# Fused patch embedding, attention and FFN: the down product moved behind the next image's scores

## Chip, cores and metric

One core of one Trainium2 chip. The metric is the device time of one execution in microseconds (us).

## What is computed

The reference, cut to what matters (64 images, 3 x 224 x 224 pixels, 77 text tokens each, width 256):

```python
h = patches(x) @ W_embed + b_embed + pos_embed        # 196 tokens of 256
h = concatenate([h, txt], axis=1)                     # 273 tokens
x = layernorm(h)
q, k, v = x @ Wq.T, x @ Wk.T, x @ Wv.T
y = softmax(q @ k.T) @ v + x
h = h + y / norm(y)
z = layernorm(h)
hid = silu(z @ wg.T) * (z @ wu.T)                     # hidden width 768, int8-valued weights
h = h + hid @ wd.T                                    # the "down" product
```

## The kernel before

Everything is float32. A product on TensorE is made of float32r parts: each operand is split into a high part (written by ScalarE as a rounding copy) and a low part (source minus high, by VectorE from PSUM or by GpSimd from SBUF), and two or three part products are added up in one PSUM bank. All engines run one instruction stream each, in an order written out by hand, and meet through semaphores.

The work is a pipeline over images with one **slot** for each. The slot of image n makes the attention of n, the FFN of image m = n - 1, and the embedding and projection of image n + 1. Slots come in pairs (the pixels of two images are transposed together) and in quads: of the 273 tokens of an image 256 are two full tiles, and the 17 left over of four images are gathered into one tile of 68 rows ("rem", the shared rows). j = 0 to 3 counts the images in a quad. Odd slots are j = 1 and 3, even ones j = 0 and 2. The loop runs 14 bodies of four slots (j = 3, 0, 1, 2); the other slots are written out before and after it. In the slot j = 3 the attention, norm and statistics of the shared rows are done too; in the slot j = 0 the FFN is 324 columns wide instead of 256.

On TensorE an odd slot runs: `scores(n, 0)`, `transpose_z` of image m, `scores(n, 1)`, `scores(n, 2)`, then `gate` and `up` products of six hidden chunks c = 0 to 5 between `transpose_probs`, `embed(1)`, `weigh`, `attend`, `transpose_x` of image n + 1; at its end `gates(5)`, `ups(5)`, `fills(1)` (transposes of pixels), `project` of image n + 1 (12 products), `fills(2)`, and `down` (24 products, two tiles of tokens by six chunks by two parts; 36 where the shared rows are included). An even slot is alike, with `embed(0)` (18 products of 392 columns) ahead of `project`.

Three hand-overs matter here.

- `fill(1)` waits until the low part of the first x tile is written (`tp_split`), `project` until both are, `transpose_x(.., 1)` and `embed(0)` of an even slot until the low part of `fill(5)` is. Those are subtractions of VectorE at line L1239, in the order of its stream.
- `scores(n, 0)` waits for `proj_split`: both halves of the projection must have been rounded by ScalarE and subtracted by VectorE (`projection_lo`). On VectorE these two stand behind `add_normed` (L1300, which waits for the norm `rnorm` that GpSimd makes from ScalarE's sums of squares) and `h2_statistics`.
- A hidden chunk goes through `tanh` (ScalarE), `gate` and `times_up` (VectorE), `hidden_hi` (ScalarE), `hid_lo` (GpSimd) before `down` can read it. `hid_split` counts that.

The FFN uses three PSUM banks `fb[0..2]` in turn; the down product writes `fb[0]` (shared rows `fb[1]`), and `finish` on VectorE adds it to h.

After the last slot the FFN of image 63 runs alone: twelve products over the three banks, then 36 down products, one tile of tokens after the other, `finish` (512 columns) and `finish_rem`.

Of the kernel before, what the change touches and what calls it, by code (L numbers as in the profile page):

```python
# [17 lines left out]
def fusion_layer(nc, x, txt, w_embed, b_embed, pos_embed, wq, wk, wv, w_gate, w_up, w_down, out):  # L18
# [83 lines left out]
    class Slot:  # L102


        def __init__(self, kind, k, j, quad):
# [6 lines left out]
            self.ff = kind != FIRST  # L112
            self.ahead = kind != END
# [34 lines left out]
    with ExitStack() as ctx:  # L148
# [89 lines left out]
        EMB = ab[2]  # L238

# [68 lines left out]
        downed_rem = sem("downed_rem")  # L308
        finished = sem("finished")
# [24 lines left out]
        def _(sp):  # L334
# [17 lines left out]
            sp.sem_inc(stored_rem, 16 * QUAD)  # L352
            sp.dma_start(wstage[0][:, 0:DC * dim].rearrange("p (c d) -> p c d", c=DC),
# [78 lines left out]
            for par in range(2):  # L432
                sp.wait_ge(stored[par], 16 * pairs)
# [3 lines left out]
        def _(pool):  # L437
# [61 lines left out]
            def normalise_z_rem():  # L499
                nc.gpsimd.tensor_scalar(z_rem[:, :], h2_rem, rstd[1][0:RROWS, T:T + 1],  # L500
                                        shift[1][0:RROWS, T:T + 1], ALU.mult, ALU.add).then_inc(normed_rem[1], 1)

# [43 lines left out]
            def odd_slot(s):  # L546
# [17 lines left out]
                low(2)  # L564
                gather_u_rem(n, s.j)
                if s.last_j:
                    low(3)
# [4 lines left out]
                low(5)  # L572
# [3 lines left out]
                if s.last_j:  # L576
                    normalise_z_rem()
# [6 lines left out]
            def even_slot(s):  # L584
# [20 lines left out]
                low(5)  # L605
                if s.ahead:
                    x_lo(n + 1, s.m_par, 0)
                inverse_std_and_shift(1, n, False, 0)
                for t in range(T):
                    normalise_z(s.par, t)  # L610
                if s.ahead:
                    x_lo(n + 1, s.m_par, 1)
# [6 lines left out]
        def _(pe):  # L619
# [154 lines left out]
            def up(m, c, ff_cols, rem_before, general):  # L774
                bank = fb[(2 * c + 1) % 3]
                if c == 0:
                    if rem_before is not None:
# [19 lines left out]
            def down(m, last, general):  # L797
                pe.wait_ge(hid_done, HC * m + HC - 1)
                for t in range(T):
                    done = down_tile(fb[0][:, t * dim:(t + 1) * dim], t * P, P, m, general)  # L800
                done.then_inc(downed, 1)
                if last:
                    down_tile(fb[1][0:RROWS, 0:dim], MAIN, RROWS, m, general).then_inc(downed_rem, 1)
# [42 lines left out]
            def odd_slot(s, general):  # L846
# [49 lines left out]
                gates(5)  # L896
                ups(5)
# [5 lines left out]
                if s.ff:  # L903
                    down(m, False, general)

            def even_slot(s, general):
# [14 lines left out]
                scores(n, 0)  # L921
                scores(n, 1)
# [3 lines left out]
                scores(n, 2)  # L926
# [26 lines left out]
                gates(5)  # L953
                ups(5)
# [11 lines left out]
                if s.ff:  # L966
                    down(m, s.m_last, general)

            def pipeline(general):
# [5 lines left out]
                end = Slot(END, pairs, QUAD - 1, quads - 1).end  # L975
                for f in range(DC):
                    transpose_z(images - 1, True, quads - 1, f, end + f, (end + f) % 2)
                pe.wait_ge(tp_split, end + 2)
                for c in range(HC):
                    gate(images - 1, c, FF_WIDE, general)  # L980
                    up(images - 1, c, FF_WIDE, None, general)
                down(images - 1, True, general)
# [10 lines left out]
        def _(act):  # L993
# [59 lines left out]

            def x_part(n, par, t):
# [14 lines left out]
            def tanh(m, c, ff_cols):  # L1069
# [3 lines left out]
                nc.scalar.activation(th[c % 2][:, 0:ff_cols], fb[(2 * c) % 3][:, 0:ff_cols], ACT.Tanh,  # L1073
# [37 lines left out]
            def odd_slot(s):  # L1111
# [9 lines left out]

                for f in range(DC):
                    tokens_hi(zT[0], f, s.ff_cols, s.use(f"z{f}"), s.bank(f"z{f}"))
                for t in range(T + 1):
                    exponentials(n, t)
# [29 lines left out]
                tanhs(5)  # L1155
                high(4)
                high(5)
# [4 lines left out]
                if s.refill:  # L1162
                    fill_hi(1, s.use("fill1"), s.bank("fill1"))
# [4 lines left out]
                if s.refill:  # L1168
                    fill_hi(2, s.use("fill2"), s.bank("fill2"))

            def even_slot(s):
# [10 lines left out]
                if s.refill:  # L1182
                    move_pixels(k + 1, 2)
                if s.ff:
                    for f in range(DC):
                        tokens_hi(zT[0], f, s.ff_cols, s.use(f"z{f}"), s.bank(f"z{f}"))
                for t in range(T + 1):
                    exponentials(n, t)
# [25 lines left out]
                tanhs(5)  # L1214
                if s.ahead:
                    x_tokens_hi(0, s.next_j, s.use("x0"), s.bank("x0"))
                    x_part(n + 1, s.m_par, 1)
                    x_tokens_hi(1, s.next_j, s.use("x1"), s.bank("x1"))
                high(4)
                high(5)  # L1220
                if s.refill:
                    embedding_out(0, k + 1)
                if s.ahead:
                    projection_hi(n + 1, 0)
                    projection_hi(n + 1, 1)

# [4 lines left out]
            for c in range(HC):  # L1231
                tanh(images - 1, c, FF_WIDE)
# [3 lines left out]
        def _(dve):  # L1236
# [88 lines left out]

            def h_statistics(n, par, use, texts, rem, quad):
# [22 lines left out]
            def gate(m, c, ff_cols):  # L1349
# [246 lines left out]
```

## Time and profile before

| | |
|---|---|
| time, median of 3 runs | 1636.45 us (1636.32 to 1636.51) |
| profiled execution | 1634.26 us, its span 1632.5 us |
| granted TensorE clock, mean | 0.989 |
| busy: TensorE, VectorE, ScalarE, GpSimd | 95%, 70%, 58%, 49% |
| DMA | 46 GB/s mean |
| one loop body (four images) | 97.1 us: the `rstd` of the shared rows starts at 637.06 us and, two bodies on, at 831.22 us |

The records of TensorE overlap: a product is shown with its whole duration (0.28 us for 256 columns), and the next one starts 0.12 us later. So the time that a stretch of products takes is read from start to start, and a wait shows as a start that comes late.

### The profile page before, as it was taken

The page shows a single profiled execution, that of the slowest core. Times are in us where ns is not written, and L with a number is a line of the kernel's source. Part 1 is how long each engine was busy: PE and PEld are TensorE (multiplying, and loading weights), DVE is VectorE, ACT ScalarE, POOL GpSimd, SP SyncE. Part 2 cuts the span into 40 slices and gives each one's busy share as a digit, 9 for nine tenths or more (in the row PEclk, how much of TensorE's full clock was granted, in tenths as well). Part 3 has the DMA queues.
Part 4 walks back from the last instruction along what each step waited for, and adds up shares of the span by engine and source line. Part 5 has one row for each costly group of instructions (what it writes and reads, how often), then busy time and mean ns, then how long its engine had stood idle before and what let it go on. Part 6 is the DMA issues. An engine that isn't in the chain of part 4 may idle for free.

```text
span 1632.5 us, 40257 instructions
## 1 busy us (share of the span) xinstructions
PE 1552.0 (95%) x11985; PEld 1507.3 (92%) x11985; DVE 1142.6 (70%) x3047; ACT 945.2 (58%) x2717; POOL 800.7 (49%) x1588
## 2 busy tenths in 40 slices
PE   5699999999999999999999999999999999999986
PEld 4599999999999999999999999999999999999985
DVE  3676776777677777676777677677667777767674
ACT  3465565665556566565566556566556656556552
POOL 1244545554544554554564454555454455454453
PEclk9799999999999999999999999999999999999998
DMA  6110212111121211112111021211112121111000
GB/s 167 44 44 20 52 47 59 49 46 35 26 59 48 57 44 39 35 40 59 48 49 50 14 56 46 57 50 46 29 33 59 48 56 45 35 39 41 29 18 15
DMA packets 44159, 74.78 MB, mean 46 GB/s; under 512 B 7060, under 2 KB 41176, under 8 KB 41432
## 3 DMA queue, kind: packets, MB, share of 16 engines
q1 hardware_dynamic: 44120, 74.28, 17.2%
q8 instruction: 21, 0.34, 0.1%
q14 instruction: 18, 0.15, 0.0%
HBM read 47.85 MB, written 17.89 MB: 40 GB/s over the span
## 4 chain that ended last, share of the span: by engine, by line
PE 74%; DVE 8%; issue 7%; POOL 7%; ACT 3%; DMA 1%; POOLq 0%; DVEq 0%; ACTq 0%; SPq 0%
PE attention L621 11%; PE attention L622 11%; PE attention L623 11%; PE feed_forward L759 10%; PE feed_forward L760 9%; PE transposing L626 8%; PE feed_forward L791 5%; PE feed_forward L794 5%; PE transposing L645 3%; POOL rstd L475 2%; POOL hid_T_lo L535 1%; DVE bn L1309 1%; POOL one_over_norm L531 1%; DVE feed_forward_parts L1359 1%; ACT z_norm L1046 1%
## 5 line engine op out<-in xcount | busy, mean ns | idle before, releaser
L535 POOL TENSOR_TENSOR hid_T_lo<-feed_forward_parts,hid_T_hi 128x256 fp32r<-128x256 f32 (+1 forms) x384 | 297.5, 782 | 120.9 <-ACT hid_T_hi L996 117.9
L1351 DVE SCALAR_TENSOR_TENSOR feed_forward_parts<-feed_forward_parts,feed_forward 128x256 f32<-128x256 f32 (+1 forms) x384 | 166.9, 435 | 99.9 <-ACT feed_forward_parts L1073 96.2
L759 PE MATMUL feed_forward<-z_T_hi,w_up_T_hi 128*128 128x256 f32 (+1 forms) x768 | 227.3, 314 | 5.7 <-DVE feed_forward_parts L1351 4.9
L1359 DVE TENSOR_TENSOR feed_forward_parts<-feed_forward_parts,feed_forward 128x256 f32<-128x256 f32 (+1 forms) x384 | 165.0, 430 | 91.4 <-PE feed_forward L760 80.0
L791 PE MATMUL feed_forward<-w_down_T_hi,hid_T_hi 128*128 128x256 f32 (+1 forms) x864 | 215.2, 288 | 12.6 <-POOL hid_T_lo L535 12.6
L759 PE MATMUL feed_forward<-z_T_hi,w_gate_T_hi 128*128 128x256 f32 (+1 forms) x768 | 218.2, 302 | 1.2 <-DVE z_T_lo L1239 1.2
L996 ACT ACTIVATE hid_T_hi<-feed_forward_parts 128x256 fp32r<-128x256 f32 (+1 forms) x384 | 164.6, 429 | 80.6 <-DVE feed_forward_parts L1359 80.5
L794 PE MATMUL feed_forward<-w_down_T_hi,hid_T_lo 128*128 128x256 f32 (+1 forms) x864 | 210.5, 282 | 0.0
L760 PE MATMUL feed_forward<-z_T_lo,w_up_T_hi 128*128 128x256 f32 (+1 forms) x768 | 207.8, 289 | 0.0
L760 PE MATMUL feed_forward<-z_T_lo,w_gate_T_hi 128*128 128x256 f32 (+1 forms) x768 | 207.8, 289 | 0.0
L470 POOL TENSOR_TENSOR minus_mean<-mean_var,minus_one 128x2 f32<-128x2 f32 (+1 forms) x128 | 24.9, 194 | 371.1 <-DVE mean_var L1319 239.9
L1073 ACT ACTIVATE feed_forward_parts<-feed_forward 128x256 f32<-128x256 f32 (+1 forms) x384 | 150.3, 392 | 48.9 <-PE feed_forward L760 44.6
L791 PEld LDWEIGHTS feed_forward<-w_down_T_hi,hid_T_hi 128*128 128x128 f32 (+1 forms) x864 | 160.0, 185 | 16.5 <-POOL hid_T_lo L535 16.5
L996 ACT ACTIVATE z_T_hi<-transposing 128x256 fp32r<-128x256 f32 (+1 forms) x128 | 44.1, 396 | 220.1 <-PE transposing L626 220.0
L794 PEld LDWEIGHTS feed_forward<-w_down_T_hi,hid_T_lo 128*128 128x128 f32 (+1 forms) x864 | 159.8, 185 | 0.0
L759 PEld LDWEIGHTS feed_forward<-z_T_hi,w_up_T_hi 128*128 128x128 f32 x768 | 145.5, 189 | 13.0 <-DVE feed_forward_parts L1351 12.8
L759 PEld LDWEIGHTS feed_forward<-z_T_hi,w_gate_T_hi 128*128 128x128 f32 x768 | 145.2, 189 | 1.5 <-DVE z_T_lo L1239 1.4
L760 PEld LDWEIGHTS feed_forward<-z_T_lo,w_up_T_hi 128*128 128x128 f32 x768 | 146.2, 190 | 0.0
L760 PEld LDWEIGHTS feed_forward<-z_T_lo,w_gate_T_hi 128*128 128x128 f32 x768 | 145.5, 189 | 0.0
L621 PE MATMUL attention<-patches_T_hi,w_embed_hi 128*128 128x392 f32 x384 | 136.8, 356 | 1.2 <-DVE patches_T_lo L1239 1.2
L622 PE MATMUL attention<-patches_T_hi,w_embed_lo 128*128 128x392 f32 x384 | 132.0, 344 | 0.0
L623 PE MATMUL attention<-patches_T_lo,w_embed_hi 128*128 128x392 f32 x384 | 131.3, 342 | 0.0
(153 smaller groups left out, 4795.4 us busy)
## 6 DMA issues: line engine op xcount, KB each, us to landing
raw_pixels<-in_x SPq DMA_DIRECT2D x32, 1176.0 KB
out_h<-result SPq DMA_DIRECT2D x64, 256.0 KB, 2.1
x_rem_stacked<-x_split_rem_hi SPq DMA_DIRECT2D x128, 32.0 KB, 1.9
h<-in_txt SPq DMA_DIRECT2D x64, 60.0 KB, 1.7
x_rem_stacked<-x_split_rem_lo SPq DMA_DIRECT2D x64, 32.0 KB, 2.2
h_rem_next<-in_txt SPq DMA_DIRECT2D x64, 17.0 KB
result<-x_norm_rem_next SPq DMA_DIRECT2D x16, 68.0 KB
h_rem<-h_rem_next SPq DMA_DIRECT2D x16, 68.0 KB
```

The lines of the kernel that those rows point to most:

```text
L535: nc.gpsimd.tensor_tensor(hidT[1][:, c, 0:ff_cols], hid[HID(m_par, c)][:, 0:ff_cols], hidT[0][:, c, 0:ff_cols].bitcast(F32), ALU.subtract) ...
L621: nc.tensor.matmul(dst, left[0], right[0], start=start, stop=False)
L622: nc.tensor.matmul(dst, left[1], right[0], start=False, stop=False)
L623: return nc.tensor.matmul(dst, left[0], right[1], start=False, stop=stop)
L759: nc.tensor.matmul(dst, weights[0], right[0], start=start, stop=False)
L760: return nc.tensor.matmul(dst, weights[0], right[1], start=False, stop=stop)
L791: nc.tensor.matmul(dst, hi, wdT[0][:, c, :], start=c == 0, stop=False)
L794: done = nc.tensor.matmul(dst, lo, wdT[0][:, c, :], start=False, stop=c == HC - 1)
L996: nc.scalar.activation(dst, src, ACT.Copy).then_inc(signal, 1)
L1073: nc.scalar.activation(th[c % 2][:, 0:ff_cols], fb[(2 * c) % 3][:, 0:ff_cols], ACT.Tanh, scale=0.5 * INT_SCALE).then_inc(tanh_done, 1)
L1351: nc.vector.scalar_tensor_tensor(ga[c % 2][:, 0:ff_cols], th[c % 2][:, 0:ff_cols], 1.0, fb[(2 * c) % 3][:, 0:ff_cols], ALU.add, ALU.mult). ...
L1359: nc.vector.tensor_tensor(hid[HID(m_par, c)][:, 0:ff_cols], ga[c % 2][:, 0:ff_cols], fb[(2 * c + 1) % 3][:, 0:ff_cols], ALU.mult).then_inc ...
```

## The change

The `down` product of image m leaves the end of slot m + 1. It is made in the following slot, behind the three `scores` of that slot: the first tile of tokens ahead of `transpose_z`, the second behind it, into `fb[2]` in place of `fb[0]`; shared rows in the slot j = 1, after both. `gates(5)` and `ups(5)`, which stood ahead of the projection, now stand at the very end of the slot. VectorE, ScalarE and GpSimd follow: `finish` stands behind `tokens_lo` of z, the parts of chunk 5 behind `projection_lo`/`projection_hi`, `low(5)` behind `normalise_z`. In odd slots `fills(1)` moves ahead of `h2_statistics` on VectorE. On ScalarE the exponentials go ahead of `tokens_hi` of z.

For the shared rows: `normalise_z_rem` goes from GpSimd to ScalarE, and the layernorm statistics of the next quad's rows from the slot j = 3 to the end of the slot j = 2 (`next_rem_statistics`); GpSimd's `low(2)` goes behind `gather_u_rem` in the slot j = 3.

For the last image: the gate and up products go round five banks (`LAST`: three attention banks and two transposing banks), and the down products go chunk by chunk over three banks (`last_down`), with two additions of 256 columns in place of one of 512.

```diff
@@ gate (TensorE)
                 if c == 0:
                     if above_zero(m):
+                        pe.wait_ge(hid_done, HC * m - 1)
+                elif c == 1:
+                    if above_zero(m):
                         pe.wait_ge(finished, m)
-                elif c > 1:
+                else:
                     pe.wait_ge(hid_done, HC * m + c - 1)
@@ down (TensorE)
-            def down(m, last, general):
-                pe.wait_ge(hid_done, HC * m + HC - 1)
-                for t in range(T):
-                    done = down_tile(fb[0][:, t * dim:(t + 1) * dim], t * P, P, m, general)
-                done.then_inc(downed, 1)
+            def last_product(m, k, weights, done_sem, general):
+                c = k // 2
+                if k >= len(LAST):
+                    freed, before = divmod(k - len(LAST), 2)
+                    pe.wait_ge(hid_done if before else gated, HC * m + freed + 1)
+                for d in range(DC):
+                    done = mm_int(LAST[k % len(LAST)][:, 0:FF_WIDE], ...)
+                done.then_inc(done_sem, 1)
+            def last_down(m, general):
+                dsts = ((fb[0][:, 0:dim], 0, P), (fb[1][:, 0:dim], P, P), (fb[2][0:RROWS, 0:dim], MAIN, RROWS))
+                for c in range(HC):
+                    pe.wait_ge(hid_split, HC * m + c + 1)
+                    for i, (dst, at, rows) in enumerate(dsts):
+                        ...
+            def down(m, t, general):
+                if t == 0:
+                    pe.wait_ge(hid_done, HC * m + HC)
+                done = down_tile(fb[2][:, t * dim:(t + 1) * dim], t * P, P, m, general)
+                if t == T - 1:
+                    done.then_inc(downed, 1)
@@ odd_slot (TensorE)
-                scores(n, 0)
+                for t in range(T):
+                    scores(n, t)
+                if s.ahead:
+                    pe.wait_ge(emb_out, DC * k + 1)
+                scores(n, T)
+                if s.down:
+                    down(m - 1, 0, general)
                 for f in range(DC):
                     transpose_z(m, False, 0, f, s.use(f"z{f}"), s.bank(f"z{f}"))
-                scores(n, 1)
-                if s.ahead:
-                    pe.wait_ge(emb_out, DC * k + 1)
-                scores(n, 2)
+                if s.down:
+                    down(m - 1, 1, general)
+                if s.down_rem:
+                    down_rem(m - 1, general)
...
-                gates(5)
-                ups(5)
                 fills(1)
                 if s.ahead:
                     project(n + 1, 0, ...)
                     project(n + 1, 1, ...)
                 fills(2)
-                if s.ff:
-                    down(m, False, general)
+                gates(5)
+                ups(5)
@@ even_slot (TensorE)
                 if s.ahead:
                     transpose_x(n + 1, ..., 0, ...)
-                gates(5)
-                ups(5)
                 if s.ahead:
                     transpose_x(n + 1, ..., 1, ...)
@@ odd_slot (VectorE)
-                gates(5)
-                add_normed(n, s.par, 0)
-                ups(5)
-                add_normed(n, s.par, 1)
+                for t in range(T):
+                    add_normed(n, s.par, t)
                 if s.last_j:
                     add_normed_rem()
+                fills(1)
                 h2_statistics(n, s.par, s.last_j, s.quad)
                 if s.ahead:
                     projection_lo(n + 1, 0)
-                fills(1)
-                if s.ahead:
                     projection_lo(n + 1, 1)
                 fills(2)
-                if s.ff:
-                    finish(m, s.m_par, 16 * (k - 1))
+                gates(5)
+                ups(5)
@@ odd_slot (GpSimd)
-                low(5)
                 inverse_std_and_shift(1, n, s.last_j, s.quad)
                 for t in range(T):
                     normalise_z(s.par, t)
-                if s.last_j:
-                    normalise_z_rem()
+                low(5)
@@ ScalarE
+            def normalise_z_rem(n):
+                act.wait_ge(shifted[1], n + 1)
+                nc.scalar.activation(z_rem[:, :], h2_rem, ACT.Identity, bias=shift[1][0:RROWS, T:T + 1],
+                                     scale=rstd[1][0:RROWS, T:T + 1]).then_inc(normed_rem[1], 1)
```

## Rows read from the trace of the kernel before

**Rows 1.** The page: busy time of each engine, share of the span, instructions.

```profile
PE 1552.0 (95%) x11985; PEld 1507.3 (92%) x11985; DVE 1142.6 (70%) x3047; ACT 945.2 (58%) x2717; POOL 800.7 (49%) x1588
```

**Rows 2.** The waits of TensorE over the span: total us, times, longest.

```profile
PE feed_forward L791 <- POOL hid_T_lo L535: 12.6, 19, 1.5
PE transposing L626 <- POOL z_norm_rem L500: 10.0, 14, 0.7
```

**Rows 3.** Timeline of TensorE, slot of image j = 1: start, duration.

```profile
873.28 0.28 PE L759 MATMUL feed_forward<-z_T_hi,w_gate_T_hi 128*128 128x256 f32 x1
...
876.62 0.39 PE L621 MATMUL attention<-x_T,w_qk_hi 128*128 128x274 f32 x1
...
878.49 0.36 PE L791 MATMUL feed_forward<-w_down_T_hi,hid_T_hi 128*128 128x256 f32 x1
...
881.39 0.29 PE L621 MATMUL attention<-x_T,xw_T_hi 128*128 128x274 f32 x1
```

**Rows 4.** Timeline of VectorE, the same slot.

```profile
875.41 0.42 DVE L1239 TENSOR_TENSOR x_T<-transposing,x_T 128x256 fp32r<-128x256 f32 x1
...
876.07 0.42 DVE L1239 TENSOR_TENSOR x_T<-transposing,x_T 128x256 fp32r<-128x256 f32 x1
...
880.37 0.43 DVE L1239 TENSOR_TENSOR xw_T_lo<-attention,xw_T_hi 128x273 fp32r<-128x273 f32 x1
```

**Rows 5.** Timeline of TensorE, slot of image j = 3.

```profile
821.93 0.28 PE L759 MATMUL feed_forward<-z_T_hi,w_gate_T_hi 128*128 128x256 f32 x1
...
826.23 0.37 PE L621 MATMUL attention<-x_T,w_qk_hi 128*128 128x274 f32 x1
...
832.00 0.40 PE L621 MATMUL attention<-x_T,xw_T_hi 128*128 128x274 f32 x1
...
836.47 0.40 PE L759 MATMUL feed_forward<-z_T_hi,w_gate_T_hi 128*128 128x324 f32 x1
```

**Rows 6.** Timeline of VectorE, the same slot.

```profile
825.35 0.47 DVE L1294 SCALAR_TENSOR_TENSOR h_mid<-attention,one_over_denominator_rem,result 68x256 f32<-68x256 f32 x1
...
827.33 0.95 DVE L1300 SCALAR_TENSOR_TENSOR h_mid<-y,one_over_norm,h 128x256 f32<-128x256 f32 x1 [0.24 <-POOL one_over_norm L531]
...
831.51 0.43 DVE L1239 TENSOR_TENSOR xw_T_lo<-attention,xw_T_hi 128x273 fp32r<-128x273 f32 x1
```

**Rows 7.** Timeline of TensorE, slot of image j = 2.

```profile
797.26 0.28 PE L759 MATMUL feed_forward<-z_T_hi,w_up_T_hi 128*128 128x256 f32 x1
...
799.03 0.42 PE L621 MATMUL attention<-patches_T_hi,w_embed_hi 128*128 128x392 f32 x1
...
803.86 0.28 PE L791 MATMUL feed_forward<-w_down_T_hi,hid_T_hi 128*128 128x256 f32 x1
```

**Rows 8.** Timeline of VectorE, the same slot.

```profile
797.86 0.50 DVE L1239 TENSOR_TENSOR patches_T_lo<-transposing,patches_T_hi 128x336 fp32r<-128x336 f32 x1
...
804.49 0.44 DVE L1239 TENSOR_TENSOR xw_T_lo<-attention,xw_T_hi 128x273 fp32r<-128x273 f32 x1 [0.31 <-ACT xw_T_hi L996]
```

**Rows 9.** Groups of VectorE by line: busy us, mean ns.

```profile
L1313 DVE BATCH_NORM_STATS2 bn<-h_rem_next 68x6 f32<-68x256 f32 x16 | 6.5, 406 | 0.0
```

**Rows 10.** Timeline of TensorE, the last image j = 2.

```profile
1577.50 0.40 PE L621 MATMUL attention<-x_T,w_qk_hi 128*128 128x274 f32 x1 [2.51 <-DVE x_T L1239]
...
1583.50 0.29 PE L621 MATMUL attention<-x_T,xw_T_hi 128*128 128x274 f32 x1
```

**Rows 11.** Stretch of it: busy time by engine, granted clock, DMA share, GB/s.

```profile
1580.00:1582.00 2.00, 2.00 (x12) 2.00 (x11) 0.30 (x1) 0.00 (x0) 1.79 (x4) 0.50 0.00 0
```

**Rows 12.** Timeline of the end, four rows of three engines.

```profile
1615.00 0.42 ACT L1073 ACTIVATE feed_forward_parts<-feed_forward 128x324 f32<-128x324 f32 x1
...
1616.90 0.42 ACT L1073 ACTIVATE feed_forward_parts<-feed_forward 128x324 f32<-128x324 f32 x1
...
1623.65 0.39 PE L791 MATMUL feed_forward<-w_down_T_hi,hid_T_hi 128*128 128x256 f32 x1 [1.36 <-POOL hid_T_lo L535]
...
1626.99 0.42 DVE L1374 SCALAR_TENSOR_TENSOR result<-feed_forward,h_mid 68x256 f32<-68x256 f32 x1 [0.63 <-PE feed_forward L794]
```

More of the change, by code:

```diff
@@ L112, in __init__ @@
             self.ff = kind != FIRST
+            self.down = kind not in (FIRST, SECOND)
+            self.down_rem = self.down and j == 1
             self.ahead = kind != END
@@ L352, in _ @@
             sp.sem_inc(stored_rem, 16 * QUAD)
+            for par in range(2):
+                sp.sem_inc(stored[par], 16)
             sp.dma_start(wstage[0][:, 0:DC * dim].rearrange("p (c d) -> p c d", c=DC),
@@ L563, in odd_slot @@
                 low(1)
-                low(2)
+                if not s.last_j:
+                    low(2)
                 gather_u_rem(n, s.j)
                 if s.last_j:
+                    low(2)
                     low(3)
@@ L919, in fills @@
                         fill(j, k + 1, s.use(f"fill{j}"), s.bank(f"fill{j}"))
-                scores(n, 0)
-                scores(n, 1)
+                for t in range(T + 1):
+                    scores(n, t)
+                if s.down:
+                    down(m - 1, 0, general)
                 if s.ff:
@@ L925, in even_slot @@
                         transpose_z(m, s.m_last, s.quad - 1, f, s.use(f"z{f}"), s.bank(f"z{f}"))
-                scores(n, 2)
+                if s.down:
+                    down(m - 1, 1, general)
                 if s.ahead:
@@ L1067, in weighed_hi, with tanh @@
                 hi_part(uT[:, 0, f, :], ab[f][:, 0:tokens], weighted, DC * n + f + 1, u_hi)
-            def tanh(m, c, ff_cols):
+            def tanh(m, c, ff_cols, bank=None):
                 if above_zero(HC * m + c - 1):
@@ L1120, in high @@
                         hidden_hi(m, s.m_par, c, s.ff_cols)
+                for t in range(T + 1):
+                    exponentials(n, t)
                 for f in range(DC):
                     tokens_hi(zT[0], f, s.ff_cols, s.use(f"z{f}"), s.bank(f"z{f}"))
[L1124 to L1125 removed]
                 tanhs(0)
@@ L1183, in even_slot @@
                     move_pixels(k + 1, 2)
+                for t in range(T + 1):
+                    exponentials(n, t)
                 if s.ff:
@@ L1431, in fills @@
                         fill_lo(j, s.his(f"fill{j}"), s.bank(f"fill{j}"))
-                maxima(n, 0)
+                for t in range(T + 1):
+                    maxima(n, t)
                 for f in range(DC):
                     tokens_lo(zT, f, s.ff_cols, s.his(f"z{f}"), s.bank(f"z{f}"))
-                maxima(n, 1)
-                maxima(n, 2)
+                if s.down:
+                    finish(m - 1, s.par, 16 * (k - 1))
+                if s.down_rem:
+                    finish_rem(s.quad - 1)
                 gates(0)
@@ L1474, in odd_slot @@
                     projection_lo(n + 1, 0)
-                fills(1)
-                if s.ahead:
                     projection_lo(n + 1, 1)
                 fills(2)
-                if s.ff:
-                    finish(m, s.m_par, 16 * (k - 1))
+                gates(5)
+                ups(5)
             def even_slot(s):
@@ L1495, in fills @@
                         fill_lo(j, s.his(f"fill{j}"), s.bank(f"fill{j}"))
-                maxima(n, 0)
-                maxima(n, 1)
+                for t in range(T + 1):
+                    maxima(n, t)
                 if s.ff:
@@ L1501, in even_slot @@
                         tokens_lo(zT, f, s.ff_cols, s.his(f"z{f}"), s.bank(f"z{f}"))
-                maxima(n, 2)
+                if s.down:
+                    finish(m - 1, s.par, 16 * k)
                 if s.kind == FIRST:
@@ L1535, in even_slot @@
                 ups(4)
-                gates(5)
                 if s.ahead:
                     x_tokens_lo(0, s.next_j, s.next_quad, s.his("x0"), s.bank("x0"))
-                add_normed(n, s.par, 0)
-                ups(5)
-                add_normed(n, s.par, 1)
+                for t in range(T):
+                    add_normed(n, s.par, t)
                 if s.ahead:
@@ L1544, in even_slot @@
                 h2_statistics(n, s.par, False, 0)
+                if s.j == 2 and s.ahead and s.kind != EVEN_LAST:
+                    next_rem_statistics(s.quad + 1)
                 if s.ahead:
@@ L1547, in even_slot @@
                     projection_lo(n + 1, 1)
-                if s.ff:
-                    finish(m, s.m_par, 16 * (k - 1))
-                if s.m_last:
-                    finish_rem(s.quad - 1)
+                gates(5)
+                ups(5)
             def slot(s):
```

105 lines of the change are left out of this document (65 added, 40 removed).

## The prediction

> **What bounds the kernel.** I read the page first: TensorE is busy for 95% of the span [rows 1], and its clock is granted in full but for the start and the end. So the time is TensorE's stream plus its waits, and a change that removes no product can gain only waits. The view of its waits shows what those are: 12.6 us at `down` for the last hidden low part and 10.0 us at `transpose_z` for GpSimd's shared rows [rows 2]. Both occur in the slot j = 3. The change takes aim at them. But the idle time of that view is short of the truth, as the records overlap, so I then read the timeline from start to start. Beyond the start and the end, a loop body of 97.1 us holds some 4.6 us in which TensorE's starts come late; that is the most that the change could win there, 14 x 4.6 = 64 us.
>
> The question is what the moved work was covering. `gates(5)`, `ups(5)` and `down` were not only work, they were cover: while TensorE made them, VectorE got through its part of the hand-over to `project` and to `scores`. A down product of 24 takes 2.90 us, so 0.12 each, and the eight products of `gates(5)` and `ups(5)` take 0.95 us [rows 3]. After the change neither the 0.95 us stands ahead of `project`, nor the 2.90 us between `project` and `scores(0)`; there only the 0.95 us is left.
>
> **Slot j = 1.** The products after `attend` start at 873.28, `project` at 876.62 [rows 3]. VectorE writes the low parts of x at 875.41 and 876.07, ending 875.83 and 876.49 [rows 4]: `project` starts 0.13 behind the second. Nothing ahead of these two subtractions changes (they follow the tanh and gate of chunk 4, and these follow the squares of y, which follow `attend`). So `project` still starts at 876.62, though the 0.95 us of work has left the stretch ahead of it. TensorE waits first at `fill(1)`, which needs the first of them, then at `project`. Behind `project`, before: 1.87 us to the start of `down` (12 products, four pixel transposes), 2.90 us of `down`, `scores(0)` at 881.39 [rows 3]. After: 1.87 + 0.08 + 0.95, that is TensorE at `scores(0)` at 879.5. But VectorE's second `projection_lo` starts at 880.37 and ends at 880.80 [rows 4]. In its stream the gate and product of chunk 5 go from ahead of it to behind it (two times about 0.33, start to start), nothing else changes but the order. So it ends at about 880.1, and `scores(0)` starts there: a wait of 0.6. In all `scores(0)` comes 881.39 - 880.12 = 1.27 earlier, but 2.90 us of down product are still to be made: +1.63 us. Against it stands 0.2 that I estimate for the transposes of the embedding in the next slot, which now have a down tile as cover; **+1.4**.
>
> **Slot j = 3.** Here VectorE's chain is longest. From the products after `attend` at 821.93, the shared rows' y comes at 825.35, the first `add_normed` at 827.33 (it waits for the norm; this one takes 0.95 us), the second `projection_lo` at 831.51, ending 831.94, and `scores(0)` starts at 832.00 [rows 5, 6]. That is 10.07 us, of which the change takes off only the product of chunk 5 (0.33), so 9.8. TensorE's own work in this stretch is now: four products each of gate 4 and up 4 with the transposes of x between (1.5), the shared rows' attend (0.8), `fill(1)` (0.4), `project` and `fill(2)` (1.85), `gates(5)`, `ups(5)` (1.0), and it waits some 1.1 ahead of `project` for the shared y: it is at `scores(0)` 6.9 us after 821.93. It then waits for 2.9 us. Before, the 2.90 us of `down` filled that hole. So `scores(0)` starts 0.27 earlier and has 2.90 of work left behind: +2.63. Gained: the wait of `transpose_z`, 10.0 us in 14 times by the waits [rows 2], 0.9 with the late start behind it; 0.2 at the embedding; and 0.4 since the statistics of the shared rows (0.41 for the first of two instructions [rows 9]) leave VectorE's queue ahead of chunk 2 and `weighed_lo`. **+1.1**. The 12.6 us at `down` [rows 2] is no gain of its own: behind it `scores(0)` waits for `projection_lo` anyway.
>
> **Even slots.** Before, `gates(5)` and `ups(5)` stood between the two transposes of x and ahead of `embed(0)`. `embed(0)`, and the second transpose, need the low part of `fill(5)`, which VectorE starts at 797.86, ends at 798.36 [rows 8], behind the additions that wait for `attend`. After the change TensorE is there 0.48 + 0.36 + 0.08 = 0.9 us after 797.26 [rows 7], so at 798.2 for `embed`, at 797.9 for the second transpose; that one starts at 798.45. Wait 0.5, in both even slots: **+0.5** each. `scores(0)`: `down` started at 803.86 when `project` was all issued [rows 7]; the second `projection_lo` ends at 804.93 [rows 8], 1.07 later, plus 0.06 for the semaphore. The cover is 0.95, or 1.19 in the slot j = 0 with its 324 columns: **+0.2** in j = 2, nothing in j = 0. The statistics added to VectorE in j = 2 (0.4 + 0.2) lie in its wait for `project` and cost nothing; without that cover 0.6.
>
> **The hand-over behind down.** `gate(1)` now waits for `finish` (0.69 us on VectorE, from 0.28 after the last down product's slot ends), with `gate(0)`, `up(0)` as cover: 0.1 in odd slots. `up(0)` in j = 1 waits for `finish_rem` (0.42), covered by `gate(0)` alone: 0.3. Chunk 5's low part arrives on GpSimd 2.2 us after `scores(0)` starts; the down tile reads it 3.5 us after: covered, at 1 us less of cover it would still be. SP: the store waits for the later `finish`, and the move of the denominators is queued behind it, but is read only near the end of the slot; the text load stands ahead of it. Nothing.
>
> **Sum of a body:** 1.1 + (0.5 + 0.3) + (1.4) + (0.5 + 0.2 + 0.1) = 4.1 us; 14 bodies 57.4. Outside: one more slot of each kind, the last two without fills: 1.4 + 0.8, 1.1, 0.8, 1.3, 0.8 = 6.2.
>
> **The last image.** ScalarE starts a tanh at 1615.00 and the next at 1616.90 [rows 12]: 1.9 us per chunk. In its stream the tanh of c + 1 stands behind `hidden_hi` of c, which waits for VectorE's product, which waits for the tanh of c. That ring is 1.9 us whatever the banks: five banks gain nothing. The order of the down products does gain. Behind the last low part TensorE starts at 1623.65 [rows 12], and before had 26 of the 36 products left, after 6: 20 x 0.12 = 2.4 less; the result's last addition starts at 1626.99 [rows 12] and after has three additions close behind each other, so 2.1 less. **-2.1**. That `down` of image 62 is now partly made behind z, I take at nothing.
>
> **The clock.** It stands at 0.50 in a stretch of the last slot j = 2 [rows 11], that is at 1.2 GHz. Before it, TensorE had waited 2.51 us [rows 10]. From `project` to `scores` that slot took 6.0 us where j = 1 took 4.77 with a fill of 0.25 in it [rows 3, 10]: 1.5 lost. The new hole of the 15 slots j = 3 is of that size. None of the shorter waits in the body lowered the clock. Bounds: nothing, and 15 x 1.6 = 24; I take 1.0 each, 15. The Trainium skill's page "TensorE: Matmul & The Clock Gate", section "HAM oscillation - how this bites in real kernels", tells of a kernel whose array waits in each pass of a loop and then runs a part of each pass at half clock. By that rule the term would be the upper bound, 24; the trace agrees once, in rows 10 and 11.
>
> **Total:** 1634.3 (the profiled execution; span 1632.5 and 1.8 around it) + 57.4 + 6.2 - 2.1 + 15 = 1710.8. The median of the runs is 2.2 above that execution, so 1713; I say 1712.
>
> **Rivals.**
> Case A, the forecast, with the clock falling in most slots j = 3: 1685 to 1735, chance 0.50.
> Case B, the holes open but the clock holds: 1712 - 15 = 1697, with holes a third smaller 1675; chance 0.25. For it: every hole of the body so far left the clock alone. Against: none of them was that long.
> Case C, the clock falls behind the hole of every slot j = 3 and costs its whole 1.6, and VectorE's longer `add_normed` (0.95 against the half of it elsewhere) hits j = 1 too: 1697 + 24 + 14 x 0.5 = 1728; it lies in the range, chance 0.08. For it speaks that the one such hole of the trace had this effect. (The rule of the clock page of the Trainium skill named above would end here.)
> Case D, the loss is small: VectorE, rid of `finish` and chunk 5 ahead of the projection, reaches `projection_lo` about 1.5 us earlier in both odd slots. Then the body loses about 1: 1650. Chance 0.07. Against it stand rows 4 and 6, where nothing ahead of it is taken away but 0.3 to 0.7 us. If the chain were shorter still, no change: 0.02.
> Case E, faster. One mechanism: if in j = 3 VectorE had its `projection_lo` within 6.9 us of the end of `attend`, the hole would be shut, and the waits that the change goes for would be all gain: 14 x (0.9 + 0.8 + 0.5 + 0.4 + 0.4 + 0.4) = 48, and 2 at the end: 1586. It decides at 6.9 us against 9.8 that I work out; for it speaks only that I may misread which wait holds the norm. Chance 0.08.
>
> The measurement tells 0.2% (3 us) from no change. Slower: A, B, C and D, 0.90; same 0.02; faster 0.08. The range takes A, B and C with the bounds of the clock and of the holes: 1668 to 1736.
>
> **What would show it.** In the new profile: VectorE's share falls by some 3 points with TensorE's; among TensorE's waits a large one at `scores` for `xw_T_lo` (about 2.9 us in each j = 3, 0.6 in j = 1), one at `fill` and `project` for `x_T`, and in even slots for `patches_T_lo`; none left for `z_norm_rem` or, at `down`, for `hid_T_lo`; a body of about 101 to 102 us; clock dips behind j = 3. At the end a tanh every 1.9 us still. I am wrong if `scores(0)` of j = 3 starts less than 8 us behind the end of `attend`, or if a body stays at 97 us.

## The result and the profile after

The changed kernel takes 1728.36 us (median, 1727.81 to 1729.40), the kernel before 1636.38 us beside it on the same chip: a ratio of 1.0563 [1.0545, 1.0581], **92 us slower**. The forecast was 1712 in a range of 1668 to 1736. All ratios here leave out executions more than 1.5% above the fastest of the same kernel; only experiment 2 had such, three of its six.

The page of the kernel after (busy us, share of the span, instructions). The products are the same 11985, in 5.8% more span, so every share but the idle one falls, TensorE's from 95% [rows 1] to 92%:

```profile
span 1726.9 us, 40402 instructions
PE 1585.2 (92%) x11985; PEld 1534.1 (89%) x11985; DVE 1177.1 (68%) x3048; ACT 967.9 (56%) x2733; POOL 793.7 (46%) x1572
```

TensorE's busy time grew by 33 us, though no product was added. Most of that is products at the lower clock: in experiment 6, where the loop ran at the full clock, the same 11985 products are busy for 1564.7 us. Its waits after (total us, times, longest):

```profile
PE attention L622 <- DVE xw_T_lo L1287: 45.8, 31, 2.7
PE transposing L646 <- DVE x_T L1287: 16.1, 16, 1.2
...
PE attention L622 <- DVE h_mid L1342: 10.3, 15, 0.7
PE attention L622 <- DVE x_T L1287: 8.0, 15, 3.4
PE transposing L627 <- DVE patches_T_lo L1287: 7.8, 31, 0.7
```

The wait for the shared rows' z (10.0 us, [rows 2]) is gone, and that of `down` for hidden low parts nearly so (12.6 before; 0.4 left, and 1.1 in the last image). In their place stands the wait of `scores` for the projection's low part, 45.8 us, up to 2.7 at a time, and behind it the small ones at `fill`, `project` and `transpose_x`.

**Slot j = 3**, TensorE (start, duration, [idle before <- releaser]), answering to [rows 5]: the first product after `attend`, `project`, `scores(0)`, the down tile, the next gate.

```profile
766.65 0.28 PE L760 MATMUL feed_forward<-z_T_hi,w_gate_T_hi 128*128 128x256 f32 x1
...
770.69 0.37 PE L622 MATMUL attention<-x_T,w_qk_hi 128*128 128x274 f32 x1 [0.69 <-DVE h_mid L1342]
...
776.39 0.59 PE L622 MATMUL attention<-x_T,xw_T_hi 128*128 128x274 f32 x1 [2.66 <-DVE xw_T_lo L1287]
...
780.05 0.28 PE L797 MATMUL feed_forward<-w_down_T_hi,hid_T_hi 128*128 128x256 f32 x1
...
783.87 0.39 PE L760 MATMUL feed_forward<-z_T_hi,w_gate_T_hi 128*128 128x324 f32 x1
```

VectorE in it ([rows 6]): y of the shared rows, `add_normed`, the two `projection_lo` in one row of two.

```profile
770.08 0.47 DVE L1342 SCALAR_TENSOR_TENSOR h_mid<-attention,one_over_denominator_rem,result 68x256 f32<-68x256 f32 x1
772.06 1.34 DVE L1348 SCALAR_TENSOR_TENSOR h_mid<-y,one_over_norm,h 128x256 f32<-128x256 f32 x2 [1.51 <-POOL one_over_norm L533]
...
775.54 0.79 DVE L1287 TENSOR_TENSOR xw_T_lo<-attention,xw_T_hi 128x273 fp32r<-128x273 f32 x2
```

`project` starts 4.04 us and `scores(0)` 9.74 us after the first row: 10.07 before, now 0.33 earlier, with the whole down product still to come and a hole of 2.66 us ahead. The first product behind the hole lasts 0.59 instead of 0.40. Stretches around it (width, busy us of TensorE, its loads, VectorE, ScalarE, GpSimd; granted clock, DMA share, GB/s):

```profile
776.00:778.00 2.00, 1.61 (x7) 1.61 (x8) 1.49 (x4) 0.65 (x2) 1.56 (x4) 0.50 0.00 0
778.00:780.00 2.00, 2.00 (x13) 2.00 (x13) 0.89 (x2) 1.58 (x5) 2.00 (x5) 0.68 0.00 0
780.00:782.00 2.00, 2.00 (x20) 2.00 (x19) 0.43 (x1) 1.16 (x5) 1.87 (x5) 1.00 0.00 0
```

The clock is granted at 0.50, that is 1.2 GHz, for some 3.4 us in each of the 14 bodies (three of them have it twice as long), and falls within 1 us of the start of `scores(0)`. The 18 products of `scores` take 3.66 us there; in experiment 5, at the full clock, 2.39.

**Slot j = 1** ([rows 3]), the same three places, and the start of `scores(0)` and of `embed(0)` in j = 2 ([rows 7]):

```profile
821.59 0.28 PE L760 MATMUL feed_forward<-z_T_hi,w_gate_T_hi 128*128 128x256 f32 x1
...
824.92 0.39 PE L622 MATMUL attention<-x_T,w_qk_hi 128*128 128x274 f32 x1 [0.15 <-DVE x_T L1287]
...
828.36 0.39 PE L622 MATMUL attention<-x_T,xw_T_hi 128*128 128x274 f32 x1 [0.38 <-DVE xw_T_lo L1287]
...
844.06 0.28 PE L760 MATMUL feed_forward<-z_T_hi,w_up_T_hi 128*128 128x256 f32 x1
...
845.22 0.44 PE L627 MATMUL transposing<-identity,x_norm 128*128 128x128 f32 x2 [0.30 <-DVE patches_T_lo L1287]
845.42 0.42 PE L622 MATMUL attention<-patches_T_hi,w_embed_hi 128*128 128x392 f32 x1
...
851.37 0.40 PE L622 MATMUL attention<-x_T,xw_T_hi 128*128 128x274 f32 x1
```

**The end** ([rows 12]): two tanhs of the last image 1.89 us apart (1.90 before), and the last three additions close behind each other.

```profile
1710.76 0.43 ACT L1118 ACTIVATE feed_forward_parts<-transposing 128x324 f32<-128x324 f32 x1
1712.65 0.42 ACT L1118 ACTIVATE feed_forward_parts<-attention 128x324 f32<-128x324 f32 x1
...
1720.01 0.76 DVE L1626 SCALAR_TENSOR_TENSOR result<-feed_forward,h_mid 128x256 f32<-128x256 f32 x2 [2.11 <-PE feed_forward L824]
1720.68 0.41 DVE L1428 SCALAR_TENSOR_TENSOR result<-feed_forward,h_mid 68x256 f32<-68x256 f32 x1
```

**Where the 94.4 us of span went.** Measured from the shared rows' `attend` of one quad to that of the next, a body went from 97.07 to 103.11 us on average: 14 x 6.04 = 84.6. The start, up to the first of these, grew by 5.4 (144.63 to 150.03), the last four images by 6.1 (93.0 to 99.14), and the tail shrank by 1.6 (35.8 to 34.2). The body is the firm one of these: kernels that differ only in the last image (experiments 7 to 10) have it at 97.07 to 97.08, but their start anywhere from 144.5 to 145.9.

### The profile page after: what moved, and what is told of

Same layout as the page of the kernel before. It is cut to its first block, busy times and chain, and to the rows that moved or that the text cites. A ratio compares the mean times of both kernels' runs of the same rounds, so it can differ in the third digit from the quotient of the medians.

```text
span 1726.9 us, 40402 instructions
## 1 busy us (share of the span) xinstructions
PE 1585.2 (92%) x11985; PEld 1534.1 (89%) x11985; DVE 1177.1 (68%) x3048; ACT 967.9 (56%) x2733; POOL 793.7 (46%) x1572
## 4 chain that ended last, share of the span: by engine, by line
PE 72%; DVE 12%; issue 8%; POOL 4%; ACT 3%; DMA 1%; DVEq 0%; POOLq 0%; ACTq 0%; SPq 0%
PE attention L622 12%; PE attention L623 11%; PE attention L624 11%; PE feed_forward L760 8%; PE feed_forward L761 8%; PE transposing L627 7%; PE feed_forward L797 6%; PE feed_forward L800 6%; PE transposing L646 2%; DVE patches_T_lo L1287 2%; DVE h_mid L1348 2%; DVE bn L1357 2%; POOL hid_T_lo L537 1%; DVE xw_T_lo L1287 1%; POOL one_over_norm L533 1%
## 5 line engine op out<-in xcount | busy, mean ns | idle before, releaser
L760 PE MATMUL feed_forward<-z_T_hi,w_up_T_hi 128*128 128x256 f32 (+1 forms) x756 | 220.7, 310 | 2.0
L761 PE MATMUL feed_forward<-z_T_lo,w_gate_T_hi 128*128 128x256 f32 (+1 forms) x756 | 203.7, 288 | 0.0
L761 PE MATMUL feed_forward<-z_T_lo,w_up_T_hi 128*128 128x256 f32 (+1 forms) x756 | 203.6, 288 | 0.0
L1405 DVE SCALAR_TENSOR_TENSOR feed_forward_parts<-feed_forward_parts,feed_forward 128x256 f32<-128x256 f32 (+1 forms) x378 | 163.2, 432 | 48.5 <-ACT feed_forward_parts L1118 41.8
L622 PE MATMUL attention<-x_T,xw_T_hi 128*128 128x274 f32 x384 | 128.8, 335 | 52.4 <-DVE xw_T_lo L1287 45.8
L622 PEld LDWEIGHTS attention<-x_T,xw_T_hi 128*128 128x128 f32 x384 | 83.6, 218 | 62.8 <-DVE xw_T_lo L1287 55.8
L1315 DVE TENSOR_REDUCE minus_max<-attention 128x1 f32<-128x273 f32 (+1 forms) x192 | 84.0, 438 | 74.7 <-PE attention L624 74.7
```

Source lines behind the costliest of these rows:

```text
L622: nc.tensor.matmul(dst, left[0], right[0], start=start, stop=False)
L760: nc.tensor.matmul(dst, weights[0], right[0], start=start, stop=False)
L761: return nc.tensor.matmul(dst, weights[0], right[1], start=False, stop=stop)
L1405: nc.vector.scalar_tensor_tensor(ga[c % 2][:, 0:ff_cols], th[c % 2][:, 0:ff_cols], 1.0, (bank or fb[(2 * c) % 3])[:, 0:ff_cols], ALU.add, ...
```

## The experiments

Each ran beside the kernel before on the same chip, and ratios are against that. "After" and "before" say which kernel was edited.

**1. Is the missing cover the cause?** After, with chunk 5 back ahead of the projection on all engines; the down product stays behind the scores.

```diff
                     attend_rem(n)
+                gates(5)
+                ups(5)
                 fills(1)
...
                 fills(2)
-                gates(5)
-                ups(5)
```

> The changed kernel with gates(5) and ups(5) put back ahead of the projection on all four compute engines; the down product stays behind the next scores. Theory of the lost cover: this makes it slower still, since now nothing at all stands between project and scores(0): scores(0) starts 10.0 us after attend in j = 3 (9.7 in the changed kernel), 7.5 in j = 1 (6.8), 7.7 and 8.1 in the even slots (7.3 and 7.4); some 2 us a body, 1728 + 30 = 1758, and up to 20 more if the longer holes of j = 1 lower the clock too: 1750 to 1785. The rival, that the late chunk 5 is what costs, says 1650 to 1695.

1771.48 us (1770.45 to 1771.71), ratio 1.0824 [1.0804, 1.0844]; a body takes 105.87. Nothing is left behind `project` to cover the hand-over, and the wait is now in every slot:

```profile
PE attention L623 <- DVE xw_T_lo L1287: 123.8, 62, 4.0
```

`scores(0)` starts 10.08 us behind the end of `attend` in j = 3, 7.58 in j = 1, 7.73 and 8.10 in the even slots, each within 0.1 of what was expected. So the loss follows from the down product's leaving, and moving chunk 5 behind `project` wins 43 us of it back: of 2.76 us a body some 2.2 by the earlier `scores(0)`, and the other 0.5 behind it, where the clock is down for 6.8 us in every body here. The other explanation, that chunk 5's new place is what costs, is ruled out.

**2. Chunk 5 late, the down product where it was.** Before, with the same move the other way: `gates(5)`, `ups(5)` behind `fills(2)` and ahead of `down`, and the other engines' parts with them.

> The kernel before with only gates(5) and ups(5) (and their parts on the other engines) moved behind the projection; down stays between project and scores. Theory of the lost cover: the 0.95 us is lost ahead of the projection in odd slots and 0.5 in even ones, as in the changed kernel, and the down product now waits for chunk 5's low part, which stands behind z on GpSimd: about 4 us in j = 3, 3 in j = 1, 1 to 1.3 in each even slot, 9 us a body, 1636 + 130 = 1770 (1730 to 1790). The rival, that only the place of down costs, says 1636 to 1655.

1847.48 us, the median of the three executions that count (1846.95 to 1857.6; the other three took 1901 to 1918); ratio 1.1319 [1.1274, 1.1365]. Slower, as expected, but far above the 1730 to 1790 that was expected. The profile is of one of those left out, the one of 1917.5 us, and shows two things:

```profile
PE feed_forward L790 <- POOL hid_T_lo L535: 151.8, 66, 6.2
PE attention L620 <- issue: 51.5, 14, 5.9
...
q8 instruction: 138, 2.26, 0.5%
```

The first is the expected wait, of `down` for the late chunk, in every slot. The second wasn't expected: of the 14 waits for issue one (5.9) stands at 81 us, where every kernel has such a wait (5.7 before), but the other 13 stand at the head of the loop body, 3.3 to 3.8 us each, and the instruction queue moved 2.26 MB in 138 transfers, where the kernel before has 21 and 0.34 MB. The clock is down for some 12 us of a body, in two or three places. What brings the waits for issue on stays open: the profile counts as many instructions as before, 40257. So this run bears out the direction of its forecast, but is no measure of what the late chunk alone costs.

**3. The shared rows' part alone**, on before: z of the shared rows on ScalarE, their statistics in j = 2, `low(2)` behind the gather.

> The kernel before with only the shared-row part of the change: z of the shared rows on ScalarE, the statistics of the next quad's rows in the slot j = 2, low(2) behind the gather in j = 3. Theory: a gain by itself, since it takes 0.4 us ahead of weighed_lo in j = 3 and the 0.53 us of the third normalisation ahead of transpose_z: 0.9 us a body, 1636 - 13 = 1623 (1618 to 1630). Rival: it is part of the loss (ScalarE blocked behind z): 1640 or more.

1621.29 us (1619.85 to 1622.70), ratio 0.9905 [0.9886, 0.9923]; a body 96.12 instead of 97.07. This part of the change is a gain of 15.5 us by the ratio, and takes away the wait for the shared rows' z; it needs no other place for the down product.

**4. What does the clock cost?** After, with products in the hole of j = 3 whose result nobody reads: first 16 of float32r.

```diff
                 ups(5)
+                if s.last_j and s.ahead:
+                    pe.wait_ge(hid_done, HC * m + HC - 1)
+                    for i in range(16):
+                        nc.tensor.matmul(fb[0][:, 0:MAIN], wgT[0][:, 0, 0:P], zT[0][:, 0, 0:MAIN],
+                                         start=i == 0, stop=i == 16 - 1)
```

> The changed kernel with 16 products more, of 256 columns, whose result nobody reads, between ups(5) and scores(0) of every slot j = 3 of the loop: they take 1.9 us of a wait of 2.9. Theory (the wait lowers the clock, and nothing else does): the granted clock stays full through the loop though TensorE does more work, each body gets 1.3 to 2.7 us shorter, 1728 - 25 = 1703 (1698 to 1710). Rival, the clock falls for another reason or costs nothing: 1728 or more.

1751.84 us (1743.83 to 1757.60), ratio 1.0708 [1.0663, 1.0752]: slower than the kernel after, where a gain was expected. The clock fell in 8 places of the loop only, none of them behind the filled hole. But the instruction wait of experiment 2 was there again, at the head of 13 bodies, 1.4 to 3.1 us each (the longest below, 6.2, is again the one near 81 us); it hid what the clock gave, and each of the 8 falls begins within 1.5 us of the end of one. One of them, and the stretch that it begins:

```profile
PE attention L622 <- issue: 37.0, 14, 6.2
...
q8 instruction: 139, 2.28, 0.6%
```

```profile
757.28 0.39 PE L622 MATMUL attention<-x_T,xw_T_hi 128*128 128x274 f32 x1 [2.23 <-issue]
...
757.00:761.00 4.00, 3.72 (x19) 3.72 (x20) 0.88 (x2) 1.16 (x4) 1.55 (x3) 0.63 0.02 4
```

**5. The same with four products** of plain float32, of constants; so the loop's code grows little.

```diff
+                    for i in range(4):
+                        nc.tensor.matmul(fb[0][:, 0:dim], ident[:, :], pos[:, 0, :],
+                                         start=i == 0, stop=i == 4 - 1)
```

> The changed kernel with four products more (128 x 128 by 256 columns, plain float32, a constant tile, nobody reads the result) between ups(5) and scores(0) of each slot j = 3 of the loop. The run before it did this with 16 float32r products and got a wait of 2.3 us and more of the kind issue once a body, with 139 transfers of the instruction queue in place of 21, so what it measured of the clock was buried. If the theory of the clock holds and four instructions more don't bring that wait: 21 transfers, full clock in most bodies, 1.3 us or more less in each of them, 1728 - 20 = 1708 (1700 to 1715). If the longer code itself is what brings the wait, even four more do: 1735 to 1755 with some 139 transfers. If the clock is no matter: 1728.

1704.12 us (1703.53 to 1705.19), ratio 1.0417 [1.0401, 1.0433]: **more work on the engine that bounds the kernel, and 24 us less.** TensorE in the hole and at `scores(0)`, the stretch, and the instruction queue:

```profile
762.74 1.89 PE L945 MATMUL feed_forward<-pos_bias,identity 128*128 128x256 f32 x8
...
765.56 0.39 PE L622 MATMUL attention<-x_T,xw_T_hi 128*128 128x274 f32 x1 [0.94 <-DVE xw_T_lo L1292]
```

```profile
762.00:766.00 4.00, 3.06 (x19) 2.51 (x18) 4.00 (x14) 1.28 (x5) 1.06 (x3) 1.00 0.00 0
```

```profile
q8 instruction: 21, 0.34, 0.1%
```

`scores(0)` starts 9.75 us behind the end of `attend`, as in the kernel after; only the clock differs, 1.00 here and 0.50 there. A body takes 101.38 us. So of a body's 6.04, 1.73 is the clock and 4.31 the lost cover, net of what the change gains.

**6. The projection ahead of the statistics** in odd slots of after: VectorE makes `projection_lo` before `h2_statistics`.

```diff
                 fills(1)
-                h2_statistics(n, s.par, s.last_j, s.quad)
                 if s.ahead:
                     projection_lo(n + 1, 0)
                     projection_lo(n + 1, 1)
+                h2_statistics(n, s.par, s.last_j, s.quad)
```

> The changed kernel with VectorE's two projection_lo ahead of h2_statistics in odd slots. Theory that the sum of the chain is too long for the cover that is left: scores(0) of j = 3 starts 1.2 us earlier (8.5 after attend, not 9.7) and of j = 1 0.5 earlier, but z and with it chunk 5's low part on GpSimd come 0.8 later, and the down tile now waits 1.3 and 0.9 us for it; only the clock gains where the wait is split in two: 1705 to 1728. Rival, that only the order in VectorE's queue is at fault: the 1.2 and 0.5 us stay gained, 1.7 a body and the clock with it: 1675 to 1695.

1713.97 us (1712.33 to 1714.88), ratio 1.0477 [1.0461, 1.0493]; a body 102.05, clock never down in the loop. TensorE in j = 3, `attend` having ended at 759.2:

```profile
767.62 0.40 PE L622 MATMUL attention<-x_T,xw_T_hi 128*128 128x274 f32 x1 [1.33 <-DVE xw_T_lo L1287]
...
772.63 0.38 PE L797 MATMUL feed_forward<-w_down_T_hi,hid_T_hi 128*128 128x256 f32 x1 [1.04 <-POOL hid_T_lo L537]
```

`scores(0)` comes 1.3 earlier, and the down tile then waits for chunk 5's low part, which still is as late: the hole moved, in two pieces. All that is left of the gain is the clock, and not all of that: against experiment 5, which has the full clock too, a body takes 0.67 us more. The two `scores(0)` of the odd slots come 1.33 and 0.55 earlier, but the stretches behind them, with the down tiles, take 1.5 and 1.0 longer.

**7 to 10. The last image**, on before. 7: down products chunk by chunk over three banks, gate and up on their three banks. 8: the same with gate and up on five. 9 and 10: as 7 and 8, with ScalarE's ring opened:

```diff
             for c in range(HC):
                 tanh(images - 1, c, FF_WIDE)
-                hidden_hi(images - 1, 1, c, FF_WIDE)
+                if c > 0:
+                    hidden_hi(images - 1, 1, c - 1, FF_WIDE)
+            hidden_hi(images - 1, 1, HC - 1, FF_WIDE)
```

> The kernel before with only the order of the last 36 down products changed, chunk by chunk into three banks (attention banks), and two additions in place of one; the gate and up products stay on three banks. Theory: 20 products of 0.12 us no longer stand behind the last low part: 2.1 to 2.4 us less, 1634.1. Rival: nothing, since the stores end last: 1636.

> The same with five banks for the gate and up products of the last image, as in the change. Theory: ScalarE's ring (tanh of c + 1 behind hidden_hi of c) sets 1.9 us a chunk with any number of banks, so this equals the run with the order only, within 0.5 us: 1634. Rival, the banks set the pace: up to 4 us less, 1630.

> The kernel before with the order of the last down products changed and, on ScalarE, the tanh of c + 1 put ahead of hidden_hi of c for the last image; three banks as before. Theory of the ring: with the ring open the banks come next, since gate(c) waits for the product of c - 2 and up(c) for the gate of c - 1: the pace of a chunk falls from 1.9 us to some 1.3 to 1.6, so 1 to 2.5 us less than the order alone (1633.5): 1631 to 1632.5. If the ring is no limit: 1633.5.

> The same with five banks. Theory: now the five banks are worth something; VectorE's two instructions set about 1.05 us a chunk, five chunks x 0.8 = 4 us less than the order alone: 1629.5, and less than with three banks. Rival, the tail is hidden behind something else: 1633.5.

| | us | ratio | a tanh every |
|---|---|---|---|
| 7, three banks | 1633.47 | 0.9988 [0.9979, 0.9997] | 1.89 |
| 8, five banks | 1634.67 | 0.9991 [0.9982, 1.0000] | 1.89 |
| 9, three, ring open | 1633.35 | 0.9975 [0.9966, 0.9985] | 1.24 to 1.34 |
| 10, five, ring open | 1633.90 | 0.9975 [0.9965, 0.9986] | 1.19 |

The order of the down products is worth about 2 us; five banks nothing, with the ring closed or open. The opened ring takes the distance of two tanhs from 1.89 to 1.3 and 1.2 us, and 2.1 and 2.6 us off the whole by the ratios (0.0013 and 0.0016 of 1636), with intervals that overlap: likely, not certain. For 9 that is within what was expected; for 10, 4 us was expected. From the first tanh to the last it is 7.30 us in 9 and 7.09 in 10, since the first two are 2.16 apart in both: so two banks more had only 0.2 us left to win.

**11. The parts that gain**, on before: 3 and 10 together.

> The kernel before with what paid by itself: the shared-row part, the order of the last down products, five banks with the ring open; gates(5), ups(5) and down stay where they were. Theory, the parts add up: 1621.3 - 2.5 - 4 = 1615 (1612 to 1619), faster than the kernel before and than the changed one. If the parts of the end and the shared rows overlap (z of the last image): up to 1620.

1618.22 us (1616.13 to 1618.42), ratio 0.9877 [0.9862, 0.9892]: 20 us (18 to 23) faster than the kernel before, where 3 and 10 give 15.5 and 4.1 by their ratios, and by the two ratios some 110 faster than the one after.

## Why the prediction was right, and where its sum was off

- **The cover.** Right. `scores(0)` of j = 3 was forecast 9.8 us behind the end of `attend` and came at 9.74; `project` 4.0 (its 6.9 less the 1.85 and 1.0) and 4.04; `scores(0)` of j = 1 6.84 and 6.77, `embed(0)` of j = 2 1.4 and 1.36. Experiment 1 shows that this is the mechanism. Two small readings were off without harm: the terms that the prediction lists for TensorE in j = 3 add up to 6.65, not 6.9, though 6.9 is what was measured; and of the two waits of [rows 2], `transpose_z` waits at the head of the slot j = 0, and of the 12.6 us at `down` only 8.2 (15 waits of 0.55) are in j = 3, the rest in the last images.
- **The bodies.** Forecast 4.1 us each, 57.4; by experiment 5, with the clock held, 4.31 each, 60.3. From `scores(0)` to the next `scores(0)` the slots j = 3, 0, 1, 2 went from 25.29, 26.48, 22.93 and 22.38 to 27.65, 24.40, 26.30 and 23.02: the forecast's terms are about their size, though the shared rows' part, put at 0.9 and 0.4, gave 0.95 by itself (experiment 3). The small waits at `gate(1)` and `up(0)` occurred, 0.1 in j = 3 and 0.3 in j = 1 as worked out.
- **The clock: the term that was mis-sized.** The forecast took 15 of a possible 24, "1.0 each", between the bounds nothing and 15 x 1.6. The hole lowered the clock in 14 bodies of 14, and cost 1.73 a body on average by experiment 5: 24.2 in the loop. (The spans of the two kernels differ by 25.2: 24.2 in the loop, 2.1 outside it, and a tail 1.2 longer in experiment 5.) In 11 bodies the stretch from `scores(0)` to the end of `attend` takes 18.25 to 18.49 us against 16.97 in experiment 5, that is 1.3 to 1.5 more, and this is what [rows 3, 10, 11] had shown once (1.5); halving it had no row of its own. In the three bodies where the clock stayed down twice as long it takes 2.7 more, which nobody had forecast; that the sum reached the upper bound of 24 is partly due to these. The page "TensorE: Matmul & The Clock Gate" of the Trainium skill, section "HAM oscillation — how this bites in real kernels", shows a matmul kernel that waits some 3 to 5 us for data in each pass of its loop, and begins each pass with the clock lowered. This trace agrees in the pattern and differs in the size: here 2.66 us of idle were enough, with 0.50 in each pass, and 1.00 throughout with the hole filled.
- **Which case it was.** A in its mechanism, with the clock of C. The other half of C, a longer `add_normed` in j = 1, added nothing: the first half took 0.97 us there in the kernel before too, and the two take 1.35 us after (1.34 in j = 3). It grew in the even slots instead (0.48 and 0.89 to 1.10 and 1.10 us in j = 0, 0.54 and 0.75 to 0.95 and 0.96 in j = 2), where VectorE waits for the projection anyway. That is most of why VectorE's busy time rose by 34 us and its share fell by 2 points and not by the 3 forecast. So that the total came to C's 1728 is chance: C had 7 us for this, and the loss outside the loop, which its sum did not have, fills their place.
- **Outside the loop.** Forecast 6.2; measured 5.4 + 6.1 = 11.5. In experiment 5 they are 4.8 (149.39) and 4.7 (97.66), so some 2.1 of it is clock, which the sum had booked under that term, and some 3.2 is loss in the written-out slots that the sum did not have. Both are rough, since the start alone differs by up to 1.5 us between profiles of the same code; in which slots the loss lies was not taken apart.
- **The last image.** Forecast -2.1, with five banks at nothing; in the whole kernel -1.6 for the tail, by itself (experiment 7) -2.0 (-3.4 to -0.5). The last addition starts 1.33 us behind the last low part instead of 3.4, so the additions gained what was forecast, but from its end to the end of the kernel it is then 0.75 longer (5.81 against 5.06), in all of the experiments 7 to 10 too. Why was not tested; the three additions, and with them the stores, now stand close together.
- **Rivals.** B (clock holds) fell by the granted clock of 0.50 in every body. D, the small loss: VectorE ended `projection_lo` 0.3 earlier in j = 3 and 0.8 in j = 1, not 1.5. E decides at 6.9 us; 9.74 was measured, and even with the statistics behind the projection it is 8.4.

The sum with its measured terms: 1632.5 + 60.3 + 24.2 + 11.5 - 1.6 = 1726.9, the span.

## What to carry to other kernels

Before work is moved off a stretch, ask what it covers: the product that stands in front of a hand-over can be worth up to its own length there, whether or not it waits a little for its own input. Read the length of the chain on the slowest engine from the last common event to the hand-over, and what TensorE has left to do in that time; the difference is the new hole. Then price the hole with the clock, in full if the trace has one such hole that lowered it; here that price was right for 11 bodies of 14 and low for three. And take a change of several parts apart: here the shared rows' part won 15 us and the last image's 2 by themselves, so, if the parts add up, the moved products lost 92 + 17 = 109. That agrees with experiment 11, which leaves them where they were and is some 110 faster than the kernel after; but no run put the down product alone back into the kernel after.

## What the runs showed of the hardware

- The clock: a hole of 2.66 us in each pass of a loop was followed each time by some 3.4 us at 1.2 GHz, or twice that; holes of 0.94, or of 1.33 and 1.04 with work between them, by none. The length of one hole does not settle it: in experiment 4 waits for issue of 2.23 to 3.14 us went with a lowered clock in 8 bodies, and two of 2.68 and 2.77 did not. Filling the hole of j = 3 with four products whose result nobody reads made the kernel 24 us faster.
- TensorE's own instructions: in two programs (40257 and 40882 instructions; others with 40257, 40402 and 40642 were spared) 13 of the 14 passes began with a wait for issue, 3.3 to 3.8 us in the one and 1.4 to 3.1 in the other, with 138 and 139 transfers in the instruction queue instead of 21. Which property of a program decides it was not found.
